# Second residual half kept in SBUF and normed by four tiles; the first gate/up block computed without the seven-product split

**Profile.** One profiled execution on the slowest core, in us unless ns is written; L12 is line 12 of the kernel. 1 busy time (PEld: TensorE's weight loads), 2 busy tenths in 40 slices (PEclk: granted clock), 3 DMA queues, 4 the chain that ended last, 5 costly groups with the idle time before them and its releaser, 6 DMA issues.

```text
span 4462.8 us, 54140 instructions; the slowest of 8 cores (4419.9 to 4462.8 us)
## 1 busy us (share of the span) xinstructions
PE 4322.3 (97%) x19704; PEld 1924.9 (43%) x19704; DVE 2729.2 (61%) x2829; ACT 467.5 (10%) x810; POOL 153.8 (3%) x252
## 2 busy tenths in 40 slices
PE   6999999886999999999999999999999999999999
PEld 1444444432444444444444444444444444444444
DVE  6132002468676777767676767677566777777775
ACT  0000103340111111111111111111000000000000
POOL 0000000110000000000000000000000000000000
PEclk7999999997999999999999999999989999999999
DMA  7844544583233232323232333323454444444443
GB/s 123 128 62 69 77 72 76 164 255 119 98 109 107 104 107 100 115 95 114 97 116 99 107 103 108 108 98 113 146 198 111 105 105 106 105 105 106 105 105 78
DMA packets 161395, 492.79 MB, mean 110 GB/s; under 512 B 18768, under 2 KB 43376, under 8 KB 129520
## 3 DMA queue, kind: packets, MB, share of 16 engines
q1 hardware_dynamic: 129744, 343.53, 24.7%
q0 software_dynamic: 31392, 145.80, 16.0%
HBM read 500.27 MB, written 56.10 MB: 125 GB/s over the span
## 4 chain that ended last, share of the span: by engine, by line
PE 92%; DMA 3%; DVE 2%; issue 1%; ACT 1%; POOL 0%; DVEq 0%; SPq 0%; ACTq 0%; POOLq 0%
PE bank L990 46%; PE bank L1089 27%; PE bank L825 7%; PE bank L848 5%; PE bank L996 2%; DMA xo<-xin 2%; PE bank L886 1%; PE bank L923 1%; DMA rr<-y 1%; PE bank L966 1%; DMA x<-xin 1%; PE bank L811 1%; PE bank L808 0%; DVE b L441 0%; DVE x L322 0%
## 5 line engine op out<-in xcount | busy, mean ns | idle before, releaser
L990 PE MATMUL bank<-t,wsl 128*128 128x512 bf16 x5504 | 1246.6, 380 | 6.5 <-DVE t L526 4.8
L1089 PE MATMUL bank<-ha,dwt 128*128 128x512 bf16 x5504 | 1218.0, 386 | 7.3 <-DVE dwt L617 7.3
L990 PE MATMUL bank<-b,wsl 128*128 128x512 bf16 x4128 | 920.5, 379 | 0.9 <-ACT s L760 0.9
L1089 PEld LDWEIGHTS bank<-ha,dwt 128*128 128x128 bf16 x5504 | 545.4, 99 | 679.9 <-issue 103.1
L990 PEld LDWEIGHTS bank<-t,wsl 128*128 128x128 bf16 x5504 | 538.9, 98 | 658.4 <-issue 11.1
L617 DVE TENSOR_TENSOR dwt<-dtmp,dsz 128x1024 bf16<-128x1024 f32 (+2 forms) x384 | 427.1, 1112 | 322.2 <-PE bank L1089 322.2
L990 PEld LDWEIGHTS bank<-b,wsl 128*128 128x128 bf16 x4128 | 404.2, 98 | 489.1 <-issue 3.0
L368 DVE SCALAR_TENSOR_TENSOR wsl<-stg,sz 128x2048 bf16<-128x2048 uint16 x258 | 582.3, 2284 | 0.0
L604 DVE TENSOR_TENSOR dtmp<-dstg,dsz 128x1024 f32<-128x1024 uint16 (+2 forms) x384 | 427.9, 1114 | 48.0 <-DMA dstg<-dq 7.5
L825 PE MATMUL bank<-x,w_bf 128*128 128x512 bf16 x1536 | 358.0, 389 | 21.8 <-DVE x L326 16.6
L416 DVE TENSOR_TENSOR wsl<-wsl,wsl 128x2048 bf16<-128x2048 bf16 x86 | 105.4, 1225 | 443.8 <-PE bank L996 443.8
(11 more groups left out here) (104 smaller groups left out, 2072.7 us busy)
## 6 DMA issues: line engine op xcount, KB each, us to landing
stg<-guq SPq DMA_DIRECT2D x172, 1024.0 KB, 4.9
dstg<-dq SPq DMA_DIRECT2D x320, 256.0 KB, 2.9
w_bf<-wqkv POOLq DMA_DIRECT2D x40, 1024.0 KB, 10.7
sz<-gusz SPq DMA_DIRECT2D x86, 256.0 KB, 2.6
ha_scr<-hao POOLq DMA_DIRECT2D x43, 512.0 KB, 2.9
ha<-ha_scr POOLq DMA_DIRECT2D x10, 2048.0 KB, 9.9
x<-xin POOLq DMA_DIRECT2D x16, 1024.0 KB, 22.9
xo<-xin SPq DMA_DIRECT2D x64, 256.0 KB, 7.1
```

The source lines that it names most:

```text
L990: last = e.matmul(out=bank[:], lhsT=wslot(m, u)[:, j * 128:(j + 1) * 128], rhs=b[:, j * 512:(j + 1) * 512], start=(start and j == 0), stop ...
L1089: last = e.matmul(out=dbank(jo, t)[:], lhsT=s_dwt[x % 4][:, kk * 128:(kk + 1) * 128], rhs=s_ha[:, (b + kk) * TOK + t * 512:(b + kk) * TOK ...
```

**Timings so far.**

- median of 3 executions: 4721.84 us (4429.21, 5295.01, 4721.84)
- profiled execution, its time: 4464.3 us
- its span, slowest core: 4462.8 us (cores: 4419.9 to 4462.8)
- PE / DVE / ACT busy: 97% / 61% / 11%
- DMA, mean: 110 GB/s
- chain that ended last, by engine: PE 92%, DMA 3%, DVE 2%, issue 1%, ACT 1%
- steady loop over the blocks: about 1100 to 3230 us
- down projection: 3234 us to the end

**Task.**

```python
def reference(x, Wqkv, bqkv, Wo, bo, gate_*, up_*, down_*):   # x: [4, 2048, 4096]
    # attention, d = 1024, one head
    xn = layernorm(x)
    q, k, v = split(xn @ Wqkv + bqkv)
    x = x + softmax(q @ k.T / sqrt(d)) @ v @ Wo + bo
    # FFN, hidden size 11008, weights of 4 bits in groups of 128
    xn = layernorm(x)
    W = (q4 - zeros) * scales                # gate, up, down
    x = x + (silu(xn @ Wg.T) * (xn @ Wu.T)) @ Wd.T
    return x
```

**Change tried.** The second half's residual is written to a buffer of its own (`r1h`, 64 KB of each partition, over the output projection's weights, each tile over the weights that it has just used); it is still stored to HBM, but no longer loaded again. The norm of the second half works on four tiles in an operation, from the last tiles to the first, that of the first half on two. The first block's gate and up products are eight plain products, those of the second token half following the norm chunk by chunk. Block 0 so needs no weight sums; block 1's weights are dequantised during the projection and its four sums made between the norms. The differences of activations are made in quarters instead of halves, and some buffers change places. Below is the core of the diff; left out are semaphore counts shifted by the change, the order in which the down projection visits its first eight chunks (renamed with the buffers' places), and ScalarE's order around block 0 and 1.

```diff
 def pos(k, m):
 
+
     if m == 0:
-        return {"a0": 1, "b1": 2, "c3": 3, "a2": 4, "a4": 5, "a5": 7, "c6": 8}[k]
+        return {"c11": 2, "c21": 3, "c12": 6, "c22": 7}[k]
+    if m == 1:
+        return {"a0": 1, "b1": 4, "a2": 5, "c3": 8, "a4": 9, "a5": 11, "c6": 12}[k]
     if k == "a0":
-        return 7 * m - 1
-    n = 7 * m + {"c3": 2, "a2": 3, "b1": 4, "a4": 5, "a5": 7, "c6": 8}[k]
+        return 7 * m - 4
...
-        s_rr = [at(f"rr{i}", 193.5 + 2 * i, 512, F32) for i in range(4)]
-        s_t2 = [at("l2t0", 32, 512, F32), at("l2t1", 96, 512, F32)]
-        s_rs2 = [at("l2r0", 34, 512, F32), at("l2r1", 98, 512, F32)]
-        s_mr2 = [at("l2m0", 36, 512, F32), at("l2m1", 100, 512, F32)]
+        s_rr = [at(f"rr{i}", 193.5 + 4 * i, 1024, F32) for i in range(2)]
+        s_r1h = at("r1h", 64, NHC * 512, F32)
+        s_t2 = [at("l2t0", 32, 512, F32), at("l2t1", 189.5, 512, F32)]
+        s_rs2 = [at("l2r0", 34, 512, F32), at("l2r1", 191.5, 512, F32)]
+        s_mr2 = [at("l2m0", 36, 512, F32), at("l2m1", 193.5, 512, F32)]
...
-        s_b11, s_t3, s_b12, s_b21, s_t1, s_b22, s_t4 = (at(n, 16 * i, 16 * 512, BF16) for i, n in enumerate(
-            ("b11", "t3", "b12", "b21", "t1", "b22", "t4")))
-        s_tt2 = at("t2", 32, 16 * 512, BF16)
+
+        s_b11, s_t3, s_b22, s_b21, s_t1, s_t4, s_b12 = (at(n, 16 * i, 16 * 512, BF16) for i, n in enumerate(
+            ("b11", "t3", "b22", "b21", "t1", "t4", "b12")))
+        s_tt2 = at("t2", 96, 16 * 512, BF16)
...
-            def load_rr(m):
-                t, j = m // NHC, m % NHC
-                e.wait_ge(st_r1[m % 4], 16 * (m // 4 + 1))
-                if m >= 4:
-                    e.wait_ge(v_n2, m - 3)
-                e.dma_start(out=s_rr[m % 4][:],
-                            in_=d_y[:, j, t * 512:(t + 1) * 512]).then_inc(ld_rr[m % 4], 16)
+            def load_rr(k):
+                for m in (2 * k, 2 * k + 1):
+                    e.wait_ge(st_r1[m % 4], 16 * (m // 4 + 1))
+                if k >= 2:
+                    e.wait_ge(v_n2, k - 1)
+                e.dma_start(out=s_rr[k % 2][:].rearrange("p (k t) -> p k t", k=2),
+                            in_=d_y[:, 2 * k:2 * k + 2, 0:512]).then_inc(ld_rr[k % 2], 16)
...
-            def norm_mul(m):
-                e.wait_ge(ld_rr[m % 4], 16 * (m // 4 + 1))
-                rr = s_rr[m % 4][:]
-                e.tensor_mul(out=rr, in0=rr, in1=s_rs2[m // NHC][:]).then_inc(v_m2, 1)
-
-            def norm_sub(m):
-                t, j = m // NHC, m % NHC
-                e.wait_ge(v_m2, m + 1)
-                xn = ((s_b11, s_b21), (s_b12, s_b22))[t][j // 16]
-                e.tensor_sub(out=xn[:, (j % 16) * 512:(j % 16 + 1) * 512], in0=s_rr[m % 4][:],
-                             in1=s_mr2[t][:]).then_inc(v_n2, 1)
+            def norm_mul(k):
+                e.wait_ge(ld_rr[k % 2], 16 * (k // 2 + 1))
+                rr = s_rr[k % 2][:].rearrange("p (k t) -> p k t", k=2)
+                e.tensor_tensor(out=rr, in0=rr, in1=s_rs2[0][:].unsqueeze(1).to_broadcast([128, 2, 512]),
+                                op=ALU.mult).then_inc(v_m2, 1)
+
+            def norm_sub(k):
+                e.wait_ge(v_m2, k + 1)
+                xn = (s_b11, s_b21)[k // 8][:, (k % 8) * 1024:(k % 8 + 1) * 1024]
+                e.tensor_tensor(out=xn.rearrange("p (k t) -> p k t", k=2),
+                                in0=s_rr[k % 2][:].rearrange("p (k t) -> p k t", k=2),
+                                in1=s_mr2[0][:].unsqueeze(1).to_broadcast([128, 2, 512]),
+                                op=ALU.subtract).then_inc(v_n2, 1)
+
+
+            def norm4_mul(i):
+                c = NORD[i]
+                e.wait_ge(st_h[c], 64)
+                rr = s_r1h[:, c * 2048:(c + 1) * 2048].rearrange("p (k t) -> p k t", k=4)
+                e.tensor_tensor(out=rr, in0=rr, in1=s_rs2[1][:].unsqueeze(1).to_broadcast([128, 4, 512]),
+                                op=ALU.mult).then_inc(v_m2, 1)
+
+            def norm4_sub(i):
+                c = NORD[i]
+                e.wait_ge(v_m2, 16 + i + 1)
+                xn = (s_b12, s_b22)[c // 4][:, (c % 4) * 2048:(c % 4 + 1) * 2048]
+                e.tensor_tensor(out=xn.rearrange("p (k t) -> p k t", k=4),
+                                in0=s_r1h[:, c * 2048:(c + 1) * 2048].rearrange("p (k t) -> p k t", k=4),
+                                in1=s_mr2[1][:].unsqueeze(1).to_broadcast([128, 4, 512]),
+                                op=ALU.subtract).then_inc(v_n2, 1)
...
-                if n >= 4:
+                if 4 <= n < NHC:
                     e.wait_ge(st_r1[n % 4], 16 * (n // 4))
                     e.wait_ge(a_rb, 2 * (n - 4) + 2)
-                e.scalar_tensor_tensor(out=s_r1c[n % 4][:], in0=bk[n % 4][:], scalar=s_bo[:, j:j + 1],
+                r1 = s_r1c[n % 4][:] if n < NHC else s_r1h[:, j * 512:(j + 1) * 512]
+                e.scalar_tensor_tensor(out=r1, in0=bk[n % 4][:], scalar=s_bo[:, j:j + 1],
                                        in1=s_xo[n % 4][:], op0=ALU.add, op1=ALU.add).then_inc(v_r1, 1)
...
-                    make_s1(0)
-                if n == 16:
-                    make_s3(0)
-                if n == 18:
-                    make_s2(0)
+                    make_b(0)
+                if n == 17:
+                    make_a11(1)
                 if n == 20:
-                    make_s4(0)
-                if n == 22:
-                    make_b(0)
+                    make_a12(1)
+                if n == 23:
+                    make_a21(1)
+                if n == 26:
+                    make_a22(1)
+                if n == 29:
+                    make_b(1)
                 if n == 35:
                     ln2_stats(0)
-                if n >= 36:
-                    norm_mul(n - 36)
-                    if n >= 37:
-                        norm_sub(n - 37)
-            for m in range(28, NHC):
-                norm_mul(m)
-                norm_sub(m - 1)
-            norm_sub(NHC - 1)
-
+                if n >= 37 and n % 2 == 1:
+                    norm_mul((n - 37) // 2)
+                if n >= 38 and n % 2 == 0:
+                    norm_sub((n - 38) // 2)
+            norm_sub(13)
+            for k in (14, 15):
+                norm_mul(k)
+                norm_sub(k)
+
+            e.wait_ge(v_n2, 16)
             ln2_stats(1)
-            e.wait_ge(v_n2, NHC)
-            for m in range(NHC, 2 * NHC):
-                norm_mul(m)
-                if m > NHC:
-                    norm_sub(m - 1)
-                if m == NHC + 12:
-                    e.wait_ge(a_xg, 2)
-                    e.scalar_tensor_tensor(out=s_xg1[:], in0=s_xh1[:], scalar=s_msk[:, 1:2], in1=bk[6][:],
-                                           op0=ALU.mult, op1=ALU.add).then_inc(v_xg, 1)
-            norm_sub(2 * NHC - 1)
-
+            e.wait_ge(a_rb, 4 * NHC)
             for i in range(4):
-                e.wait_ge(st_r1[i], 16 * 16)
-            e.wait_ge(a_rb, 4 * NHC)
-            e.wait_ge(v_n2, 2 * NHC)
-            for i in range(2):
-                w = slice(i * 4096, (i + 1) * 4096)
-                e.tensor_sub(out=s_t3[:, w], in0=s_b22[:, w], in1=s_b12[:, w]).then_inc(v_t2, 1)
-            for i in range(2):
-                w = slice(i * 4096, (i + 1) * 4096)
-                e.tensor_sub(out=s_t1[:, w], in0=s_b12[:, w], in1=s_b11[:, w]).then_inc(v_t2, 1)
+                norm4_mul(i)
+                if i >= 1:
+                    norm4_sub(i - 1)
+            norm4_sub(3)
+            e.wait_ge(v_n2, 20)
+            make_s1(1)
+            make_s3(1)
+            make_s2(1)
+            make_s4(1)
+            e.wait_ge(a_xg, 2)
+            e.scalar_tensor_tensor(out=s_xg1[:], in0=s_xh1[:], scalar=s_msk[:, 1:2], in1=bk[4][:],
+                                   op0=ALU.mult, op1=ALU.add).then_inc(v_xg, 1)
+            for i in range(4):
+                e.wait_ge(st_r1[i], 16 * 8)
+
+            def sub4(out, in0, in1, c):
+                w = slice(c * 2048, (c + 1) * 2048)
+                e.tensor_sub(out=out[:, w], in0=in0[:, w], in1=in1[:, w]).then_inc(v_t2, 1)
+
+
+            for i in range(4, 8):
+                norm4_mul(i)
+                norm4_sub(i)
+                e.wait_ge(v_n2, 16 + i + 1)
+                if i == 7:
+
+                    for c in (3, 2, 1, 0):
+                        sub4(s_t1, s_b12, s_b11, c)
+                sub4(s_t3, s_b22, s_b12, NORD[i])
+            e.wait_ge(v_t2, 8)
+            for c in (3, 2, 1, 0):
+                if c > 0:
+                    e.wait_ge(t_n2, 8 - c)
+                else:
+                    e.wait_ge(t_xg, 2)
+                sub4(s_tt2, s_b22, s_t1, c)
             e.wait_ge(a_xg, 3)
-            e.scalar_tensor_tensor(out=s_xg2[:], in0=s_xh2[:], scalar=s_msk[:, 1:2], in1=bk[7][:],
+            e.scalar_tensor_tensor(out=s_xg2[:], in0=s_xh2[:], scalar=s_msk[:, 1:2], in1=bk[2][:],
```

(184 more changed lines are left out.)

84 lines of the change are left out of this document (40 added, 44 removed).

**Forecast.** A serial VectorE chain, not TensorE, bounds the kernel between output projection and steady loop; c3(2) at 1089 instead of 1125.6 saves 36 us. From 4429 us (shortest execution) and 4464 (profiled), the forecast was 4402 us, range 4375 to 4445.

**Effect.** The edit saved 0.55% of the run time.

The changed kernel takes 4408.27 us (median of 6 executions, lowest 4404.81). Against the kernel before, run on the same chip, the ratio is 0.9945 with a 95% interval of 0.9933 to 0.9957: 24 us less, a change within 2%. The printed median of before, 4721.84 us, comes from executions in which a die ran at a lower clock; the ratio leaves such executions out, and without them before takes 4429.2 and 4429.5 us, the changed kernel 4404.8 to 4411.6 us.

A forecast was written before the change was run, and what follows sets the result against it.

The forecast's parts named there:

- What bounds the stretch: Between output projection and steady loop: a serial VectorE chain limits, not TensorE, busy 7.86 us of 20 at clock 0.50.
- the danger that the prediction named: Clock stays at half through 320 matmuls, 138 us instead of 69; c3(2) 21 us later, 4450 us; slower: 0.03.
- the 16 added matmuls: Block 0 done without the split adds 16 matmuls on TensorE, 3.5 us.
- The norm: Second half's norm on VectorE: from 49 us to 35 us, sixteen operations of 2,048 elements at 2.2 us, without the reload.
- The eight quarter differences: Differences of activations on VectorE, said to move into this stretch from the projection, 9 us.
- The end of the chain: c6(1) ends near 1084, VectorE gives block 2's S3 near 1088.5, and c3(2) starts there instead of near 1125.6.
- The sum: Saving up to c3(2), first product of the steady loop: 1125.6 - 1089 = 36 us.
- Ahead of the statistics: Output projection keeps its transfers; its end and the end of the first half's norms stay at about 1008 us.

**Why the prediction was right in its direction and too large in its sum.**

**The main cause.** The change saves 27.6 us between the second half's layer norm statistics and the down projection (2218.2 to 2190.5 us, mean of the cores); the time falls by 24 us. Of them 19.5 us come from computing the first block in plain products, with block 1's weights dequantised during the projection, and 8.1 us from keeping the residual in SBUF. Two kernels show it, each with one of the two parts: with the residual alone the stretch took 2210.1 us, with the plain block alone (and the reload through four buffers) 2198.7 us. Each part is worth the same with and without the other, within 0.1 us. The mechanism: VectorE's serial chain of norms and differences, up to the next dequantisation, hardly shortens (68.4 to 64.3 us), but TensorE, which issued 109 matmuls in 69 us of it, now issues 260 in 64 us, and one more block lies behind it at the chain's end. A block is 25.0 us in the steady loop.

**What bounds the stretch: right.** The prediction read VectorE's chain as the limit, with TensorE idle or at half clock beside it. Before, TensorE had a granted clock of 0.66 in that chain; after, 0.97, so the danger that the prediction named, a clock at half through all the added matmuls, did not come. The cost of the 16 added matmuls was not measured alone; they lie in a stretch where TensorE still waits for VectorE. The Trainium skill says in "TensorE: Matmul & The Clock Gate", section "The HAM clock gate", that the throttled clock is the default and activity releases it; by that rule the traces agree: the same chain with more matmuls in it was granted 0.97.

**The norm: right in kind, too large.** The prediction let the second half's norm fall from 49 to 35 us by dropping the waits for the reload and by wider operations, 14 us. The 49 us were those of the slowest core; over all cores it was 47.6 us, from 46.5 to 49.3. And only the first four groups run at 2.2 us an operation (1018.28 to 1035.99); in the last four the subtraction waits for its own multiplication, and a group takes 4.78 us (1041.56 to 1046.34) instead of 4.4. The sixteen operations so take 36.8 us, and the norm itself gives 10.8 us, not 14. Of these, with the residual alone in SBUF, 8.9 us are left at the next dequantisation and 8.1 us at the down projection. The width of the operations gives 3.2 us: with one tile in an operation the stretch was that much longer. The eight quarter differences that the prediction lets move into the stretch are no new work there; before, they were four halves of the same chain (1063.39 to 1072.21, 8.8 us).

The Trainium skill, "VectorE: DVE Perf Modes", section "The TRN2 errata", has an fp32 `tensor_tensor` add of N elements take (N+151)/0.96 ns, 691 and 2291 ns for 512 and 2,048; the trace agrees for the norm's multiplications and subtractions, with 0.69 and 2.29 us. An estimate from these durations would be 0.47 us for each group of four, 7.6 us for 16 groups. The measurement decides, and it is 3.2 us: operations in a row start 0.60 and 2.20 us apart, so about 0.09 us of each lies over the operation before it.

**The end of the chain: the step that failed.** The prediction let c3(2), the first product of the steady loop, start when VectorE had made block 2's weight sum S3, 75.8 us after the statistics, and had TensorE through with c6(1), block 1's last product, 5 us before that. S3 was indeed ready at 76.9 us (1094.2 less 1017.35; the same on every core). But c3(2) started at 83.2 us (mean; 84.1 on the slowest core), 7.4 us later than forecast. It stands behind c6(1) on TensorE. c6(1) adds to a bank that VectorE's addition c22(1) must have read first, and in VectorE's order this addition stands behind four dequantisations and three weight sums. So c6(1) starts 78.7 to 78.8 us after the statistics on every core, however long TensorE has waited for it (1.8 to 4.7 us, 3.39 on the slowest core). It then takes 3.7 us at full clock, and c3(2) starts at 82.4 us on four cores; on the other four the clock is lower for a while, and it starts at 84.0 to 84.1. The 7.4 us are thus 1.1 for S3 itself, 1.9 from S3 to the addition's end, 3.7 for c6(1) and 0.8 for the clock (mean of the cores), each rounded. The prediction left out the wait of 3.82 us ahead of a0(2), block 2's first product, for its weights, too, but in this trace it only shortens the later one. The prediction followed the weights and not the additions. With the additions moved ahead of three of the dequantisations, c3(2) came 1.9 us earlier and then waited for block 2's zero points, which VectorE makes last: VectorE is the limit there in both orders that were run.

**The sum.** Forecast 36 us in this stretch, measured 27.6. The forecast's own difference, 1125.6 less 1089, is 36.6 us. Of it 7.4 us go with that step, and 1.7 us with taking the kernel before from its slowest core, whose c3(1), the same product one block earlier, started 87.4 us after the statistics (mean 85.7); 27.5 us are left. The forecast time, 4402 us, lies between what 36 us less make of the shortest execution of before (4429, so 4393) and of the profiled one (4464, so 4428). The 4464 should not have entered: its excess lies in the down projection of two cores (1229 against 1201 us), which the change does not touch, and against it a forecast of 4402 is 62 us less where 24 were measured. The measured 4408 is near the forecast by luck, because that compromise added 9 us; from 4429 the sum alone would have been 15 us too low.

**Ahead of the statistics: right that nothing is gained.** The projection's last matmuls end 2.9 us earlier (998.0 to 995.1 us, means), but the first half's norm, and with it the first group sums, are no earlier (1004.8 and 1005.2 us). I took the pairing of transfers for the reason; with single tiles the sums started at 1004.3 us, so it isn't. That the first half's reload sets that moment, with the DMA engines busy at a share of 0.82 to 0.88 from 824 to 1001 us in all three kernels, fits these numbers but was only argued.

**What stays open.** Each time gains less than its stretch: 3.5 us where the stretch falls by 8.1 (the residual alone), 11 where it falls by 19.5 (the plain block alone), 24 where it falls by 27.6 (both). The time is the slowest core's, and cores reach the statistics up to 15 us apart (19 us with the residual alone), differently in each execution; one profiled execution of each kernel can't say whether the changed kernels reach them later.

**What to carry to other kernels.**

When one engine works through a serial chain and the other idles beside it, look for work that the idle engine can do without the chain's results, even if it is more work: sixteen more matmuls fitted in beside the chain, and what counted was that a whole block (25 us) was done when the chain ended. To price such a change, follow every semaphore of the first product behind the chain and of the product ahead of it on its engine, the ones that free their banks too, not only the one for the operands. And take both ends of a difference from cores and executions that ran alike. Lastly, a reload through few buffers costs by its order: with two wide buffers and the release of one tied to the arrival of the next, the same bytes cost 23.5 us more than with four narrow ones (2222.2 against 2198.7 us).

**What the runs showed of the hardware that I had not expected.**

Waits of less than 4 us can lower the clock for what follows. On the slowest core of the changed kernel, core 3, sixteen matmuls take 5.30 us instead of 3.62 us behind waits of 3.82 us (1041.90) and 3.39 us (1096.09), and 32 take 8.36 us instead of 7.07 us behind 3.82 us (1084.13). Busy times, granted clock and DMA of those matmuls, with the undisturbed stretch at 1049 for comparison:

```profile
1042.30:1047.30 5.00, 5.00 (x17) 1.95 (x16) 4.79 (x3) 0.00 (x0) 0.00 (x0) 0.66 0.00 0
1049.00:1067.00 18.00, 18.00 (x85) 8.21 (x84) 17.38 (x11) 0.00 (x0) 0.00 (x0) 1.00 0.00 1
...
1096.10:1101.30 5.20, 5.20 (x17) 2.05 (x18) 2.41 (x5) 0.00 (x0) 0.00 (x0) 0.67 0.17 50
```

The mean clock there is 0.66, between the two levels of 1.2 and 2.4 GHz: part of the matmuls ran at either. So each of these waits costs that core its length and 1.3 to 1.7 us more.

The length of the wait alone does not tell the price. The same two waits, ahead of a0(2) and of c6(1), on cores 2, 4 and 5 of that execution, in this order:

```profile
1079.58 8.75 PE L1037 MATMUL bank<-b,wsl 128*128 128x512 bf16 x32 [3.83 <-DVE wsl L380]
1091.54 3.61 PE L1037 MATMUL bank<-t,wsl 128*128 128x512 bf16 x15 [3.00 <-DVE s L595]
...
1076.59 9.73 PE L1037 MATMUL bank<-b,wsl 128*128 128x512 bf16 x32 [3.83 <-DVE wsl L380]
1088.56 5.30 PE L1037 MATMUL bank<-t,wsl 128*128 128x512 bf16 x15 [2.03 <-DVE s L595]
...
1069.90 7.07 PE L1037 MATMUL bank<-b,wsl 128*128 128x512 bf16 x32 [3.83 <-DVE wsl L380]
1081.87 5.13 PE L1037 MATMUL bank<-t,wsl 128*128 128x512 bf16 x16 [4.69 <-DVE s L595]
```

Behind the same 3.83 us, 32 matmuls took 7.07 us, their full speed, or 8.75 or 9.73 us. Behind 3.00 us sixteen took 3.61 us, and behind only 2.03 us they took 5.30. (x15 is one matmul missing from the trace.)
